# Gate scores as eight more columns of the value and output products

**Profile.** How to read it: one execution, slowest core, us unless ns; L and a number is a source line. 1 busy time by engine, 2 the same in 40 slices (tenths; PEclk the granted TensorE clock), 3 DMA queues, 4 the chain that set the end, 5 groups by cost and what they waited for, 6 DMA issues and landing times. The chain is left out here.

```text
span 1666.7 us, 43170 instructions
## 1 busy us (share of the span) xinstructions
PE 1572.2 (94%) x11856; PEld 1372.4 (82%) x11856; DVE 1194.6 (72%) x4724; ACT 985.2 (59%) x3093; POOL 956.0 (57%) x1691
## 2 busy tenths in 40 slices
PE   6999999999999999999999999976289999999996
PEld 6899999999999999989999899965167777777774
DVE  4677888878888788887888788887745555555554
ACT  4687787787877888777887778776111111111111
POOL 3345655666556666566665666556236566565555
PEclk9999999999999999999999999977599999999998
DMA  6888788888878878788887877794658898898886
GB/s 221 224 233 212 233 243 238 251 242 234 247 232 251 247 228 247 227 242 239 222 242 228 241 231 220 226 293 143 220 101 165 160 176 160 163 173 160 160 162 106
DMA packets 188619, 351.84 MB, mean 211 GB/s; under 512 B 20960, under 2 KB 30304, under 8 KB 188256
## 3 DMA queue, kind: packets, MB, share of 16 engines
q1 hardware_dynamic: 135520, 238.47, 51.2%
q0 software_dynamic: 29680, 69.55, 21.9%
q10 hardware_dynamic: 23184, 41.05, 7.6%
HBM read 189.48 MB, written 159.52 MB: 209 GB/s over the span
## 5 line engine op out<-in xcount | busy, mean ns | idle before, releaser
L654 ACT ACTIVATE prob<-prob,nmax 128x128 f32<-128x128 f32 x1024 | 398.8, 393 | 166.4 <-DVE amax L803 155.7
L1067 POOL TENSOR_TENSOR prob<-prob,rinv 128x512 f32<-128x512 f32 x256 | 262.6, 1046 | 223.4 <-DVE rinv L820 223.0
L799 DVE CUSTOM_DVE_ANT_0 prob<-ps_s,bias 128x128 f32<-128x128 f32 x1024 | 237.6, 287 | 168.7 <-PE ps_s L516 129.4
L1261 POOL DMA_INDIRECT out<-yt,token x135 | 212.1, 1571 | 199.0 <-DVE yt L1227 80.2
L1199 ACT ACTIVATE xgT_hi<-ps_x 128x512 fp32r<-128x512 f32 x135 | 80.7, 598 | 385.7 <-PE ps_x L1184 323.2
L1178 PE MATMUL ps_y<-we,xgT_hi 128*128 x540 | 260.6, 483 | 5.3 <-DVE xgT_lo L1218 5.3
L1179 PE MATMUL ps_y<-we,xgT_hi 128*128 x540 | 214.9, 398 | 0.0
L1180 PE MATMUL ps_y<-we,xgT_lo 128*128 x540 | 213.6, 396 | 0.0
L654 ACT ACTIVATION_READ_ACCUMULATOR prob<-prob,nmax 128x1 f32 x1024 | 194.6, 190 | 0.0
L803 DVE TENSOR_REDUCE amax<-prob 128x4 f32<-128x512 f32 x256 | 175.7, 686 | 8.9
L525 PE MATMUL ps_t<-const,prob 128*128 128x128 f32 x1024 | 165.1, 285 | 11.0 <-ACT pT L692 8.6
(11 more groups left out here) (151 smaller groups left out, 4352.8 us busy)
## 6 DMA issues: line engine op xcount, KB each, us to landing
ks<-kq_parts SPq DMA_DIRECT2D x192, 256.0 KB, 4.2
qs<-kq_parts SPq DMA_DIRECT2D x192, 256.0 KB, 6.4
xg<-x_lists ACTq DMA_DIRECT2D x135, 260.5 KB
xin<-x SPq DMA_DIRECT2D x64, 256.0 KB, 7.1
kq_parts<-kT_hi SPq DMA_DIRECT2D x32, 512.0 KB, 4.0
kq_parts<-kT_lo SPq DMA_DIRECT2D x32, 512.0 KB, 5.1
kq_parts<-qT_hi SPq DMA_DIRECT2D x32, 512.0 KB
kq_parts<-qT_lo SPq DMA_DIRECT2D x32, 512.0 KB
```

The source lines that it names most:

```text
L654: last = nc.scalar.activation(prob[:, r, c, h, :], prob[:, r, c, h, :], ACT.Exp, bias=nmax[:, r, i:i + 1], scale=-1.0, accum_out=rsum[:, r ...
L799: last = nc.vector.tensor_tensor_reduce(out=prob[:, r, c, h, :], in0=ps_s[c % 2][:, P * h:P * h + P], in1=bias[:, b % 4, :], scale=-1.0, s ...
L1067: tt(prob[:, r, q], prob[:, r, q], rinv[:, r, HC * q:HC * q + HC].unsqueeze(2).to_broadcast([P, HC, P]), ALU.mult)\
L1261: pool.indirect_dma_start(out=out, out_offset=bass.IndirectOffsetOnAxis(ap=token[:, m, :], axis=0), in_=yt[:, r, :], in_offset=None, compu ...
```

**Old kernel.**

| what | value |
|---|---|
| time, median of three runs (lowest, highest) | 1966.91 us (1665.33, 3047.72) |
| profiled execution, its own time; its span | 1668.54 us; 1666.7 us |
| busy over the span: TensorE, VectorE, ScalarE, GpSimd | 1572.2, 1194.6, 985.2, 956.0 us |
| busy from 600 to 800 us: TensorE, VectorE, ScalarE, GpSimd | 199.98, 161.07, 158.04, 124.47 us |
| granted TensorE clock from 600 to 800 us | 1.00 |
| busy from 1150 to 1280 us, the end of phase A: TensorE, VectorE, ScalarE, GpSimd | 86.42, 76.02, 24.00, 52.87 us |
| busy from 1280 to 1666 us, phase B: TensorE | 371.80 us of 386 |
| one K product, from its first matmul's start (613.31) to the next work's (616.26) | 2.95 us |
| the summing products of the gate (616.26 to 616.62) | 0.36 us |
| the placing operations of a pair on VectorE (638.82 to 640.47) | 1.65 us |

**Computes.**

```python
# per block of 128 rows; H = 16 heads, D = 512, E = 8 experts, K = 2
n = layernorm(x)
q, k, v = n @ Wq.T, n @ Wk.T, n @ Wv.T
p = softmax(q @ k.T * D**-0.5 + adj + adj)        # per head; rows of zeros give zero
x1 = x + (p @ v) @ Wo.T
n2 = layernorm(x1)
scores = maximum(n2 @ gate_W + gate_b, 1e-4)
g = softmax(scores); top = the two largest of g
w = maximum(g, 0.1) / (sum of maximum(g, 0.1) over top)
out = x1 + sum over top of w * (n2 @ expert_W[e] + expert_b[e]) / K
```

**Change tried.** The gate scores are worked out from linear parts. The gate weights G become eight more columns of the value weights (x G, copied by ScalarE with a factor that takes the norm's scale out again), and Wo G becomes eight more columns of the output weights; their sum, moved by the difference of the two means times the column sums of G, and scaled by the second norm, gives the score. The transposes of the new rows, the gate products and the products that sum them are gone. As 512 + 8 columns do not fit one PSUM bank, each V and O product is made in two halves: the left 256 columns in the old bank, the right 256 + 8 in `ps_g` (V) or `ps_m` (O). Wo is transposed once at the start and multiplied by G. The placing operations move from quarter 2 to quarter 1 of their turn.

```diff
+        cols = {"k": D, "q": D, "v": D + E, "o": D + E}
         for n in "kqv":
-            w_hi[n], w_lo[n] = sb(f"w{n}_hi", [P, DC, D], f32r), sb(f"w{n}_lo", [P, DC, D], f32r)
+            w_hi[n], w_lo[n] = sb(f"w{n}_hi", [P, DC, cols[n]], f32r), sb(f"w{n}_lo", [P, DC, cols[n]], f32r)
...
-        G_T, G_S, G_P = ps_g[:, 0:2 * P], ps_g[:, 2 * P:2 * P + 2 * E], ps_g[:, 3 * P:3 * P + 3 * E]
+        LEFT, RIGHT, WIDE = slice(0, D // 2), slice(D // 2, D), slice(D // 2, D + E)
+        G_V, G_P = ps_g[:, 0:D // 2 + E], ps_g[:, 3 * P:3 * P + 3 * E]
+        G_O = ps_m[:, 0:D // 2 + E]
+        O_W, O_S = ps_o[:, 0:DC * E], ps_o[:, DC * E:DC * E + E]
...
-            if t % 2 == 0 and c % 2 == 0:
-                return ("X2", t - 4 + c // 2, 0) if ok(t - 4 + c // 2) else None
             return None
+        def beside(t, c):
+            unit = big(t, c)
+            return unit if unit and unit[0] == "O" else small(t, c)
...
-                kind, n, part = unit
-                if kind == "X":
-                    pe.wait_ge(xn_done, 2 * n + 2)
-                else:
-                    pe.wait_ge(xn2_done, n + 1)
-                wait_bank(before_in(small, 1, t, c))
+                _, n, part = unit
+                pe.wait_ge(xn_done, 2 * n + 2)
+                wait_bank(before_in(beside, 1, t, c))
                 for i in range(DC):
-                    if kind == "X":
-                        cc, r = 2 * part + i // 2, i % 2
-                        in_ = xin[:, 2 * (n % 2) + r, P * cc:P * cc + P]
-                    else:
-                        in_ = xn2[:, n % 4, P * i:P * i + P]
-                    last = nc.tensor.transpose(ps_m[:, P * i:P * i + P], in_, ident)
-                last.then_inc(X_full if kind == "X" else X2_full, 1)
+                    cc, r = 2 * part + i // 2, i % 2
+                    last = nc.tensor.transpose(ps_m[:, P * i:P * i + P], xin[:, 2 * (n % 2) + r, P * cc:P * cc + P], ident)
+                last.then_inc(X_full, 1)
...
                     pe.wait_ge(oT_lo_done, n + 1)
                     if n == 0:
-                        pe.wait_ge(w_lo_done["o"], SPLITS["o"])
+                        pe.wait_ge(w_lo_done["o"], SPLITS["o"] + 1)
                     wait_bank(before_in(big, 2, t, c))
                     for i in range(DC):
-                        last = three(bank[:, :], oT_hi[:, i, :], oT_lo[:, i, :], w_hi["o"][:, i, :], w_lo["o"][:, i, :], i == 0, i == DC - 1)
+                        three(bank[:, LEFT], oT_hi[:, i, :], oT_lo[:, i, :], w_hi["o"][:, i, LEFT], w_lo["o"][:, i, LEFT], i == 0, i == DC - 1)
+                    wait_bank(before_in(beside, 1, t, c))
+                    for i in range(DC):
+                        last = three(G_O, oT_hi[:, i, :], oT_lo[:, i, :], w_hi["o"][:, i, WIDE], w_lo["o"][:, i, WIDE], i == 0, i == DC - 1)
                     last.then_inc(O_full, 1)
                 elif kind == "V":
                     if n == 0:
-                        pe.wait_ge(w_lo_done["v"], SPLITS["v"])
+                        pe.wait_ge(w_lo_done["v"], SPLITS["v"] + 1)
                     wait_bank(before_in(big, 2, t, c))
                     own = slice(P * part, P * part + P)
                     for i in range(DC):
-                        last = three(bank[:, :], xT_hi[:, r, i, own], xT_lo[:, r, i, own], w_hi["v"][:, i, :], w_lo["v"][:, i, :], i == 0, i == DC - 1)
+                        three(bank[:, LEFT], xT_hi[:, r, i, own], xT_lo[:, r, i, own], w_hi["v"][:, i, LEFT], w_lo["v"][:, i, LEFT], i == 0, i == DC - 1)
+                    if 2 * n + part:
+                        pe.wait_ge(v_done, 2 * n + part)
+                    if part == 0 and okp((t - 6) // 2):
+                        pe.wait_ge(place_step, PLACE * ((t - 6) // 2) + 1)
+                    for i in range(DC):
+                        last = three(G_V, xT_hi[:, r, i, own], xT_lo[:, r, i, own], w_hi["v"][:, i, WIDE], w_lo["v"][:, i, WIDE], i == 0, i == DC - 1)
                     last.then_inc(V_full, 1)
...
-            def gate(p):
-                pe.wait_ge(xn2T_done, 2 * p + 2)
-                if p == 0:
-                    pe.wait_ge(small_in, 32)
-                else:
-                    pe.wait_ge(place_step, PLACE * (p - 1) + 1)
-                for cc in range(DC):
-                    last = mm(ps_g[HD * cc:HD * cc + HD, 0:2 * P], gate_w[:, cc, :], xn2T[:, cc, :], start=True, stop=True)
-                last.then_inc(gate_full, 1)
+            turned = [ps_t, ps_o, ps_g, ps_s[1]]
+            def turn_wo():
+                pe.wait_ge(stage_in["o"][0], 16)
+                pe.wait_ge(v_done, 2)
+                for o in range(DC):
+                    for i in range(DC):
+                        last = nc.tensor.transpose(turned[o][:, P * i:P * i + P], stage("o")[:, i, P * o:P * o + P], ident)
+                    last.then_inc(wt_full, 1)
+            def wo_times_gate():
+                pe.wait_ge(wt_read, 2)
+                pe.wait_ge(consts_done, 4)
+                for i in range(DC):
+                    for o in range(DC):
+                        mm(O_W[:, E * i:E * i + E], pT[:, o, i, :], gate_w[:, o, :], start=o == 0, stop=o == DC - 1)
+                for o in range(DC):
+                    last = mm(O_S, all_one[:, :], gate_w[:, o, :], start=o == 0, stop=o == DC - 1)
+                last.then_inc(wg_full, 1)
...
-                    p = (t - 5) // 2
-                    if c == 0 and t % 2 and okp(p):
-                        gate(p)
                     if c == 0 and ok(t - 2):
                         for q in range(DC):
                             times_v(t - 2, q)
                     if ok(t - 1):
                         transpose_probs(t - 1, c)
                     transposes(t, c)
-                    project(t, c)
-                    p = (t - 5) // 2
-                    if c == 1 and t % 2 and okp(p):
-                        pe.wait_ge(gT_done, p + 1)
-                        if p == 0:
-                            pe.wait_ge(const_in, 16)
-                        for r in range(2):
-                            last = mm(G_S[:, E * r:E * r + E], gT[:, P * r:P * r + P], const[:, C_SEL:C_SEL + E], start=True, stop=True)
-                        last.then_inc(gsum_full, 1)
                     p = (t - 6) // 2
                     if c == 1 and t % 2 == 0 and okp(p):
-                        pe.wait_ge(route_step, ROUTE * p + 15)
-                        if p == 0:
-                            pe.wait_ge(consts_done, 3)
+                        pe.wait_ge(route_step, ROUTE * p + 16)
+                        if p >= 1:
+                            pe.wait_ge(place_step, PLACE * (p - 1) + 1)
                         mm(G_P, tri[:, :], mask_sum[:, :, :].rearrange("p a e -> p (a e)"), start=True, stop=False)
                         mm(G_P[:, E:3 * E], ones[:, :], mask_sum[:, 0:2, :].rearrange("p a e -> p (a e)"), start=False, stop=False)
                         mm(G_P[:, 2 * E:3 * E], ones[:, :], mask_sum[:, 0, :], start=False, stop=True).then_inc(place_full, 1)
+                    if (t, c) == (-1, 2):
+                        turn_wo()
+                    project(t, c)
+                    if (t, c) == (0, 1):
+                        wo_times_gate()
...
                     act.wait_ge(V_full, 2 * n + part + 1)
-                    if n >= 2:
-                        act.wait_ge(pv_done, DC * (2 * (n - 2) + part) + DC)
-                    nc.scalar.activation(vv[:, 2 * (n % 2) + part, :], bank[:, :], ACT.Copy).then_inc(v_done, 1)
+                    b = 2 * n + part
+                    if b >= 4:
+                        act.wait_ge(pv_done, DC * (b - 4) + DC)
+                    nc.scalar.activation(vv[:, b % 4, LEFT], bank[:, LEFT], ACT.Copy)
+                    nc.scalar.activation(vv[:, b % 4, RIGHT], G_V[:, LEFT], ACT.Copy)
+                    if b >= 8:
+                        act.wait_ge(x1_done, b - 7)
+                    nc.scalar.activation(gate_x[:, b % 8, :], G_V[:, D // 2:D // 2 + E], ACT.Copy, scale=sdev1[:, b % 8:b % 8 + 1]).then_inc(v_done, 1)
...
-                    nc.scalar.activation(xn2T[:, :, P * (n % 2):P * (n % 2) + P], ps_m[:, :].rearrange("p (c t) -> p c t", c=DC), ACT.Copy).then_inc(xn2T_done, 1)
...
+                    if t == -1 and c == 3:
+                        for o, bank in ((0, ps_t), (2, ps_g)):
+                            act.wait_ge(wt_full, o + 1)
+                            last = nc.scalar.activation(pT[:, o].rearrange("p h t -> p (h t)"), bank[:, :], ACT.Copy)
+                        last.then_inc(wt_read, 1)
+                    if t == 0 and c == 2:
+                        act.wait_ge(wg_full, 1)
+                        gate_hi("o", O_W.rearrange("p (c e) -> p c e", c=DC))
...
-                tt(xres[:, r, :], ps_p[0][:, :], xres[:, r, :], ALU.add).then_inc(x1_done, 1)
+                tt(xres[:, r, LEFT], ps_p[0][:, LEFT], xres[:, r, LEFT], ALU.add)
```

(152 more changed lines are left out.)

4 lines of the change are left out of this document (1 added, 3 removed).

**After the run.** Change in run time: -0.33%.

The changed kernel takes 1662.67 us (median of eleven runs, 1661.55 to 1667.12) against 1668.62 us before (median of eleven; the 1966.91 us above was the median of three, two of them disturbed). The ratio is 0.9967, with a 95% interval of 0.9958 to 0.9976: a gain of some 5.5 us, small but clear.

A forecast was written before the change was run, and what follows sets the result against it. TensorE was taken to bound the kernel in the 64 attention blocks, busy 199.98 of 200 us. The terms summed as 1666 - 30 + 22 = 1658 us; the forecast given was 1654 us, range 1632 to 1678.

The forecast's parts named there:

- little changed: Whole kernel: about 1658 us from a base of 1666; within 2% was given a chance of 0.79.
- 30 us saved in TensorE's stream: Attention blocks: removed transposes and gate products save 1.53 us per pair, split products add 0.6; net 0.95, times 32 pairs.
- 22 us given back at one new wait: Second V product's right half waits for ScalarE to empty the bank it shares with the first; about 0.7 us per pair.
- The split of a V or O product into two halves: Each V and O product becomes 24 matmuls, not 12; some 0.15 us for each of four, 0.6 us per pair.
- The chain that was named: Placing delays VectorE's maxima, then ScalarE's exponentials and copy, to near 641.0; TensorE wants the bank at 640.3.
- the placing was put at 1.65 us: VectorE: the placing operations, moved ahead of the maxima, were taken to last 1.65 us.
- The setup and the drain are about even, 2 us each way: Setup of the folded gate weights and the shorter routing chain in the drain: 2 us each way, about even.
- the prediction's own sum of 1658: Whole kernel: 1666 less 30 us of stream plus 22 us of wait gives 1658 us.

**Why the prediction was wrong in its size.**

Measured, the kernel gains 5.5 us (ratio 0.9967, 0.9958 to 0.9976). Forecast were "little changed" and 1654 us, 13 us less than before; the sum behind it had 30 us saved in TensorE's stream, 22 us given back at one new wait, and nothing for the setup at the start and the drain at the end of the attention blocks. The range held the time, and the mechanism, a shorter stream given back in part at a wait of the second V product, was there; its sizes were not.

- **The main cause of the outcome.** TensorE's own stream became 1.36 us shorter per pair of blocks, 34.56 to 33.21 us, which is 43 us over 32 pairs. Of that 0.95 us per pair, 30 us, came back as three stands (places where TensorE waits) at the two V products, whose PSUM banks other engines empty late. Of the 10.2 us that were left between the second block and block 60, the setup and the drain took 5.0 us. The runs show that order makes most of the stands: with the first V product copied ahead of ScalarE's exponentials, `qT_lo` (the low part of the Q product, which VectorE makes out of a PSUM bank) made ahead of VectorE's maxima, and the placing ahead of the weighing of the experts, the pair took 33.58 instead of 34.16 us and the kernel 1642.6 us (ratio 0.9865).
- **The stream was said to lose 0.95 us per pair; it lost 1.36.** The split of a V or O product into two halves was priced at 0.15 us and cost 0.10, four times per pair. Not counted at all was that the scores and probability transposes beside a removed step get 0.08 us shorter too (0.48 to 0.40, 0.46 to 0.38), four times per pair; the transposes that now stand ahead of the counting products get 0.08 us longer, once.
- **The stand was put at 0.7 us, behind one copy; it was 0.95 us behind three things.** The chain that was named, placing, maxima, exponentials, copy of the first V product, is there (0.06 us from the copy's end to the second right half's start), but it is 0.32 us. One of its terms was too long: the placing was put at 1.65 us, as it had been, and took 1.18 us from its first operation to the next work (634.18 to 635.36), as at its new place its cast took 0.17 us and not 0.68. The largest part, 0.43 us, is the second *left* half, waiting for `qT_lo`: the old bank's own wait, which the forecast left out. It had some 1.35 us of room before; with the counts made first and the rest of the placing put back behind the maxima, 0.11 us of it stayed. The remaining 0.21 us are the first right half waiting for the counts of the experts, which stand in the same bank. The Trainium skill, "PSUM — Partial Sum Buffer", section "PSUM bank collisions raise a hardware error", has PSUM guarded by bank and quadrant, not by address; the code's wait follows that, and the trace shows its price here.
- **"The setup and the drain are about even, 2 us each way" is the step that failed outright: put at nothing, they cost 5.0 us.** The second block's scores began at 66.85 us, 3.8 us later than before, and with the setup left out they began at 62.64 us, as early as before (63.05). Only the transposes of Wo fell into a gap; the twenty small products of Wo and the gate weights took 4.4 us in the open. The drain lost 1.2 us, where 2 us were hoped for. TensorE stood 18.0 us there for the masks of the chosen experts. Before, it stood 6.8 us for them, but also 6.8 us ahead of the transposes of the new rows and 2.0 us at the gate products, which are gone; by these sums the removed waits came back at the next step of the same chain. What makes that chain as long as before was not tested. The two errors, 1.8 and 3.2 us against the forecast, are as large as what was left of the gain.
- **The number given, 1654 us, lay 4 us under the prediction's own sum of 1658**, with no term behind it. That the sum's gain of 8 us came within 3 us of the measured one is luck: 0.41 us more saved per pair and 0.25 us more lost leave 0.16 us, some 5 us over 32 pairs, in the kernel's favour, and the start and the drain took as much.
- **The fuller VectorE** (161 to 167 us busy in 200) was not the cause by itself: the early copy and the early `qT_lo`, with the same operations, took 0.54 us off a pair. But it is not free of blame. With the rest of the placing put back behind the maxima, two waits went and the kernel took 1667.09 us: GpSimd's scatter came later, its `oT_lo` (the low part of the attention output) led the O product by 0.06 us where the changed kernel had 0.90, and the wait for the counts grew by 0.48 us. In the shorter stream, placing early is what keeps GpSimd's chain in time.

What stays open: what makes the last 0.37 us per pair above the bare stream. With three moves TensorE waits 0.27 us for ScalarE's copy of the transposed probabilities and 0.08 us for `oT_lo`, nearly all of it, but neither was moved by itself. Nor was the drain.

**What to carry to other kernels.**

Where one engine is busy all the time, price a change of its stream from start to start, neighbours included, and then go through every bank or buffer that the new stream needs, its old ones too, and ask which engine empties it and what stands ahead of that in that engine's order. Where such a wait is found, move the emptying forward in the other engine's order: that cost no work here and was worth some 17 us (ratio 0.9967 to 0.9865). One-time work counts at its full price unless the trace shows idle time at that very place in the order.

**What the runs showed of the hardware.**

Small products are dear. The twenty float32 products of 8 columns stand as forty matmuls in the trace and took 4.38 us, 0.11 us each, as much as a float32r matmul of 256 columns in the steady stretch (0.12 us); the granted clock was 1.00 in both.

The same small cast took 170 ns at one place in VectorE's order and 645 ns in the mean at another. At the slow place it runs beside GpSimd's scaling of the probabilities and ends 0.02 to 0.03 us after it in 22 of 23 pairs; in the other one the scaling was over and it took 170 ns. At the fast place GpSimd is idle. The Trainium skill, "SBUF — State Buffer", section "Who interferes with whom", tells of a port pair that VectorE and GpSimd share, in which one fully blocks the other, and lists casts among the operations that can take it; the trace agrees, with some 0.5 us for 21 of the 22 casts that met GpSimd's work.
